# Rotation table by layers, centring and score rows placed anew in the filling, and a new order behind the last unit

## The diff under test

It moves work and renames no buffer of the steady part. In the filling:

- The loads of `WOR`, `w2r` and the raw `M` come behind the second group's input, those of the second bias, `w1r` and `b1r` behind the last group's.
- TensorE runs the second group's input product directly after the first one's, and the column sums of `M` after the third one's. The score rows of tiles 0 to 4 were at steps 1, 2 and 3; now tiles 0, 1 come at step 2, 2, 3 at step 3, and 4, 5 at step 9, each pair in one bank.
- ScalarE runs a small SiLU right behind the decay set-up, and its reads of the set-up products come between the squares.
- GpSimd centres `M` in steps 1 and 2.
- VectorE builds levels 4 to 7 of the rotation table for layer 0 first, for layer 1 between the steps of the filling and in step 4, and for layers 2 and 3 one level per step in steps 5 to 8 and 9 to 12. The constants of the second bias are done in two parts, the bias product of unit 0 comes behind its other products, and the split of the score row goes from step 6 to step 13.

Behind the last unit the lists of all engines are put in another order. `keep_busy` multiplies with `M` instead of the input, 7 products as before.

```diff
-        XSTEP = {1: (0, 1, 2), 2: (3,), 3: (4,), 9: (5,), 10: (6,), 11: (7,), 12: (8,), 13: (9,), 14: (10,), 15: (11,)}
+        XSTEP = {2: (0, 1), 3: (2, 3), 9: (4, 5), 10: (6,), 11: (7,), 12: (8,), 13: (9,), 14: (10,), 15: (11,)}
...
                 if g == 0:
                     sp.dma_start(c6[:, :], c64).then_inc(s_c64, 16)
+                if g == 1:
                     sp.dma_start(WOR[:, :], woutb).then_inc(s_m, 16)
                     sp.dma_start(w2r[:, :], w2n).then_inc(s_w2, 16)
                     sp.dma_start(M[:, :, 0:AW], mraw).then_inc(s_m, 16)
-                if g == 1:
+                if g == 3:
+                    sp.dma_start(b2r[:, :, :], b2b).then_inc(s_b2, 16)
                     sp.dma_start(w1r[:, :], w1d).then_inc(s_w1, 16)
                     sp.dma_start(b1r[:, :], b1).then_inc(s_w1, 16)
-                    sp.dma_start(b2r[:, :, :], b2b).then_inc(s_b2, 16)
-                if g == 3:
...
+            act.activation(JX[:, 0:DEPTH], pol[:, 9, :], ACT.Silu).then_inc(decay, 1)
...
             # VectorE
+            def first_steps():
+                table_level(4, 0, 1)
+                sum_squares(0, sq1, ss1)
+                table_level(5, 0, 1)
+                scale_twice(0)
+                table_level(6, 0, 1)
+                table_level(7, 0, 1)
+                modulate(0)
+                first_h(1)
+
+                scan(0)
+                sum_squares(1, sq1, ss1)
+                demodulate(0)
+                table_level(4, 1, 2)
+                scale_twice(1)
...
             def step(s):
...
-                if s == 1:
-                    ffn_constants()
+                if s == 4:
+                    table_level(7, 1, 2)
+                if 5 <= s < 9:
+                    table_level(s - 1, 2, 3)
+                if 9 <= s < 13:
+                    table_level(s - 5, 3, 4)
                 if GROUPS <= s + 1 < STEPS:
                     sum_squares(s + 1, sq1, ss1)
...
-                if s == LATE0 + 2:
+                if s == 13:
                     score_rows()
...
             # VectorE behind the last unit
             unscore(7)
+            learned(6)
             log_inverse()
+            learned(7)
             select(1)
-            learned(4)
-            learned(5)
-            learned(6)
-            learned(7)
             gate_sum()
...
             # TensorE
             first_h(0)
+            first_h(1)
             mix_columns()
             setup_ffn()
-            column_sums()
-            first_h(1)
-            for s in range(UNITS + 1):
+            first_steps()
+            for s in range(3, UNITS + 1):
                 step(s)
...
+            def first_steps():
+                turn1(0)
+                first_h(2)
+                column_sums()
+
+                mix_in(0)
+                turn1(1)
+                first_h(3)
+
+                turn2(0, 0)
+                mix_in(1)
+                turn1(2)
+                hidden(0)
+                for t in XSTEP[2]:
+                    project_x(t)
...
             # TensorE behind the last unit
             scores(1)
             scores(2)
-            scores(3)
             keep_busy(3)
             mean_sum()
+            turn_q(5)
+            scores(3)
+            keep_busy(1)
             turn_e(0, 0)
             turn_q(6)
```

More of the change, by code:

```diff
@@ L274, in build, with x_bank @@
         LATE_OUTS = (2, 4, 5, 7, 8)
-        XSTEP = {1: (0, 1, 2), 2: (3,), 3: (4,), 9: (5,), 10: (6,), 11: (7,), 12: (8,), 13: (9,), 14: (10,), 15: (11,)}
-        XBANK = {1: bank[6], 2: bank[7]}
+        XSTEP = {2: (0, 1), 3: (2, 3), 9: (4, 5), 10: (6,), 11: (7,), 12: (8,), 13: (9,), 14: (10,), 15: (11,)}
+        XPAIR = {ts[0]: ts for ts in XSTEP.values() if len(ts) == 2}
+        XSECOND = {ts[1]: ts for ts in XPAIR.values()}
+        def x_bank(t):
+            at = HW if t in XSECOND else 0
+            return LB[:, at:at + XW]
         BATCHES = ((0, 4), (4, 8), (8, 12), (12, 16))
@@ L358, in step @@
                     norm(s, ss1, rs1)
-                if s == 0:
-                    centre_m(2)
-                    centre_m(3)
+                if s == 2:
+                    for c in range(1, VC):
+                        centre_m(c)
                 if s + 1 < GROUPS:
@@ L367, in step @@
                     norm(s - 1, ss2, rs2)
+                if s == 1:
+                    centre_m(0)
             def centre_m(c):
@@ L498, in _ @@
             cross(0)
+            rho(0)
             cross(1)
[L500 removed]
+            norm(UNITS + 2, ss1, rs1)
             first_rstd(0)
[L502 to L503 removed]
             rho(1)
@@ L507, in _ @@
             rho(2)
+            carried(0)
             norm(UNITS + 3, ss1, rs1)
             first_rstd(2)
+            carried(1)
             cross(3)
             rho(3)
-            carried(1)
             carried(2)
@@ L521, in _ @@
             gate_level()
+            mix_constants()
             gate()
@@ L577, in input_squares @@
                 act.wait_ge(s_x[g], 16)
+                if g == 1:
+                    act.wait_ge(decay, 2)
+            def input_squares(a, b):
                 for t in range(a, b):
@@ L652, in step @@
                     square(s, (h0_done, s + 1), sq1)
-                if s == 2:
[L654 to L660, removed]
+                ffn = 0 <= s - 2 < UNITS
+                if s + 1 < GROUPS:
+                    input_mean(s + 1)
+                    if s < 2:
+                        input_squares((s + 1) * GT, (s + 2) * GT)
+                if s == 0:
+                    mix_rows()
+                if s == 1:
+                    square(0, (a1, 1), sq2)
+                if s == 2:
+                    input_squares(3 * GT, 3 * GT + 2)
+                    z_out(0)
+                    input_squares(3 * GT + 2, 4 * GT)
+                    square(1, (a1, 2), sq2)
                 if s < UNITS:
@@ L664, in step @@
                     last_z(s)
+                if s == 0:
+                    ffn_out()
+                if s == 1:
+                    column_means()
                 if s >= 3:
@@ L671, in step @@
                     square(s + 1, (a2, s - GROUPS + 2), sq1)
-                if ffn:
+                if ffn and s >= 3:
                     z_out(s - 2)
-                if 0 <= s - 1 < UNITS:
+                if 2 <= s - 1 < UNITS:
                     square(s - 1, (a1, s), sq2)
@@ L746, in _ @@
             z_out(UNITS - 1)
+            scaled(0)
+            scaled(1)
+            last_z(UNITS + 2)
             silu2(UNITS - 1, 0)
             silu2(UNITS - 1, 1)
-            last_z(UNITS + 2)
-            scaled(0)
-            scaled(1)
+            gelu(0)
             x_out(12)
+            gelu(1)
+            square(UNITS + 3, (a2, UNITS), sq1)
             scaled(2)
             scaled(3)
-            square(UNITS + 3, (a2, UNITS), sq1)
-            gelu(0)
+            gelu(2)
             x_out(13)
+            qt_out(0)
+            x_out(14)
+            gelu(3)
             scaled(4)
             scaled(5)
-            gelu(1)
-            qt_out(0)
-            x_out(14)
+            gelu(4)
+            last_z(UNITS + 3)
+            x_out(15)
             scaled(6)
             scaled(7)
[L765 to L768, removed]
             scaled(8)
             scaled(9)
-            gelu(4)
             qt_out(1)
@@ L779, in _ @@
             scaled(13)
-            qt_out(4)
+            qt_out(3)
             gelu(6)
-            qt_out(5)
             gelu(7)
             log_variance()
+            qt_out(4)
             exps(0)
-            exps(1)
+            qt_out(5)
             learned_exp()
             e_out(0)
-            exps(2)
+            exps(1)
+            scaled(14)
+            scaled(15)
             y_out(0)
             e_out(1)
+            qt_out(6)
+            exps(2)
+            y_out(1)
             gate_exp()
[L793 to L796, removed]
+            exps(3)
             e_out(2)
-            exps(3)
+            exps(4)
+            y_out(2)
             qt_out(7)
-            y_out(2)
-            exps(4)
             e_out(3)
+            exps(5)
+            e_out(4)
             y_out(3)
-            e_out(4)
+            e_out(5)
             f_out(0)
+            exps(6)
             y_out(4)
-            exps(5)
             f_out(1)
-            exps(6)
-            e_out(5)
-            f_out(2)
+            exps(7)
             y_out(5)
             e_out(6)
-            exps(7)
             y_out(6)
+            e_out(7)
+            f_out(2)
+            y_out(7)
             f_out(3)
-            e_out(7)
-            y_out(7)
             f_out(4)
@@ L1021, in demodulate @@
                                   ALU.mult).then_inc(w1, 1)
+            def first_steps():
[12 more added lines that the diff above has]
+                scale_twice(1)
+                table_level(5, 1, 2)
+                sum_squares(0, sq2, ss2)
```

(162 more changed lines are left out.)

36 lines of the change are left out of this document (12 added, 24 removed).

## The computation

```python
def attn(x, ...):                       # 4 layers, width 64
    h = x @ Win.T + bin
    for each layer:
        y = silu(layernorm(h, l1w, l1b))
        p = tanh(|phz|) * exp(1j * angle(phz))
        y = real(causal_convolution(y, p ** arange(L)) + lc * p ** (arange(L) + 1))
        h = h + y * scl
        y = silu(layernorm(h, l2w, l2b) @ W1.T + b1)      # 64 -> 256
        h = h + y @ W2.T + b2                             # 256 -> 64
    return layernorm(h, lnl_w, lnl_b) @ Wout.T + bout

def ffn(h, ...):
    query = h @ Wq.T
    scores = (query @ Wr.T) @ (aux_keys @ Wr.T).T / sqrt(48) + log_rel
    top 8 of 128 slots; softmax of query . key / 8 + log_rel over them
    aux = (w @ aux_values) @ Wvd.T @ Wvu.T
    var = variance of h over its columns
    norm_var = log1p(var) / (mean of log1p(var) over all tokens + 1e-6)
    learned = gelu(h @ Wu1.T + bu1) @ Wu2.T + bu2
    u = clip(0.5 * norm_var + 2.5 * sigmoid(learned), 0, 5)
    gate = sigmoid(gate_w1 * clip((u - 0.5) / 1.5, 0, 1) + gate_bias)   # 0 below 0.05
    return h + gate * aux
```

## Where the time went without the edit

| what | value |
|---|---|
| time, median of 2 runs | 211.63 us (210.46 to 212.79) |
| the profiled execution's own time | 212.89 us |
| span of the profiled execution | 210.9 us |
| TensorE busy | 185.2 us, 88% |
| VectorE busy | 152.2 us, 72% |
| ScalarE busy | 110.5 us, 52% |
| GpSimd busy | 84.0 us, 40% |

### One profiled run, no edit

How to read it: one execution, slowest core, us unless ns; L and a number is a source line. 1 busy time by engine, 2 the same in 40 slices (tenths; PEclk the granted TensorE clock), 3 DMA queues, 4 the chain that set the end, 5 groups by cost and what they waited for, 6 DMA issues and landing times.

```text
span 210.9 us, 3676 instructions
## 1 busy us (share of the span) xinstructions
PE 185.2 (88%) x1210; PEld 149.0 (71%) x1210; DVE 152.2 (72%) x475; ACT 110.5 (52%) x280; POOL 84.0 (40%) x142
## 2 busy tenths in 40 slices
PE   0899879558999988899999999999995899887992
PEld 0789779448888878788999888989983345454430
DVE  6798979662776777775666776364999578798772
ACT  2561894932565547666555565535672925555110
POOL 4124542750444404444322444455535604453500
PEclk9999999996999999999999999999999679999998
DMA  6999970000000000000000000000000000004465
GB/s 158 376 401 410 416 306 0 5 0 0 2 5 0 0 3 0 0 0 3 0 0 3 0 0 3 0 0 5 2 0 0 0 3 2 0 0 165 182 233 220
DMA packets 5504, 15.30 MB, mean 73 GB/s; under 512 B 925, under 2 KB 1965, under 8 KB 4462
## 3 DMA queue, kind: packets, MB, share of 16 engines
q1 hardware_dynamic: 5486, 15.07, 19.0%
HBM read 10.87 MB, written 4.19 MB: 71 GB/s over the span
## 4 chain that ended last, share of the span: by engine, by line
PE 59%; DVE 18%; POOL 8%; ACT 7%; issue 5%; DMA 1%; SPq 0%; POOLq 0%; DVEq 0%; ACTq 0%
PE bank L1453 14%; PE bank L1346 8%; PE bank L1438 7%; PE bank L1410 5%; POOL RS L354 4%; PE bank L1560 4%; PE bank L1398 3%; PE bank L1566 3%; DVE Z L980 2%; PE bank L1517 2%; PE bank L1386 2%; ACT XA L581 2%; PE bank L1495 2%; ACT cvst L546 1%; PE bank L1484 1%
## 5 line engine op out<-in xcount | busy, mean ns | idle before, releaser
L354 POOL TENSOR_TENSOR RS<-SS,nhalf 128x4 f32<-128x4 f32 x36 | 43.1, 1207 | 65.4 <-DVE SS L974 65.3
L974 DVE TENSOR_REDUCE SS<-SQ 128x4 f32<-128x260 f32 x36 | 15.1, 421 | 26.3 <-ACT SQ L623 25.4
L1453 PE MATMUL bank<-ffst,HD 128*128 128x128 f32 x256 | 32.8, 284 | 0.0
L1453 PEld LDWEIGHTS bank<-ffst,HD 128*128 128x128 f32 x256 | 31.4, 200 | 0.2
L1346 PE MATMUL bank<-M,XT 128*128 128x226 f32 x128 | 27.7, 361 | 0.0
L647 ACT ACTIVATE HD<-bank,b1r 128x512 f32<-128x512 f32 x32 | 20.3, 684 | 12.3 <-PE bank L1438 12.3
L1346 PEld LDWEIGHTS bank<-M,XT 128*128 128x128 f32 x128 | 23.3, 189 | 3.2 <-issue 3.0
L623 ACT ACTIVATE SQ<-bank 128x256 f32<-128x256 f32 x36 | 13.8, 384 | 18.2 <-PE bank L1453 12.3
L1013 DVE TENSOR_TENSOR_SCAN V<-cvst,U 128x514 f32<-128x514 f32 x16 | 19.5, 1218 | 0.0
L628 ACT ACTIVATE Y<-bank,cvst 128x512 f32<-128x512 f32 x16 | 12.5, 781 | 12.0 <-PE bank L1398 12.0
L1386 PE MATMUL bank<-wcc,XT 128*128 128x128 f32 x128 | 16.8, 294 | 2.0 <-DVE wcc L877 1.1
(11 more groups left out here) (264 smaller groups left out, 339.4 us busy)
## 6 DMA issues: line engine op xcount, KB each, us to landing
XT<-in_xT SPq DMA_DIRECT2D x4, 1024.0 KB, 12.4
X<-in_x SPq DMA_DIRECT2D x4, 1024.0 KB, 14.2
out<-X SPq DMA_DIRECT2D x8, 512.0 KB, 2.8
w1r<-in_w1d SPq DMA_DIRECT2D x1, 516.0 KB, 12.1
lt<-in_late SPq DMA_DIRECT2D x1, 449.5 KB, 19.2
M<-in_mraw SPq DMA_DIRECT2D x1, 448.0 KB
w2r<-in_w2n SPq DMA_DIRECT2D x1, 256.0 KB, 7.4
winr<-in_win SPq DMA_DIRECT2D x1, 254.0 KB, 2.7
```

The costliest lines, as they stand in the source:

```text
L354: pool.tensor_tensor(RS[:, g, :], SS[:, g, :], nhalf[:, :], ALU.pow).then_inc(done, 1)
L974: dve.tensor_reduce(SS[:, g, :], SQ[:, g, :, :], AX.X, ALU.add).then_inc(done, 1)
L1453: last = pe.matmul(HK[g][:, j * P:(j + 1) * P], HD[:, u % 2, a, at:at + P], ffst[:, L, a * P:(a + 1) * P], start=False, stop=True, skip_gr ...
```

## Forecast, written ahead of the run

It took the filling as waiting for inputs, the steady part as TensorE-bound (25.00 of 25 us), the tail as VectorE waits. Terms -4 -1 +1.7 +1 -1.5 +0.7 -2.5 = -5.6 us gave 206.0 us, range 201.5 to 211.0.

## Measured

New time over old: 0.9671, so faster.

The changed kernel takes 204.57 us (median of 11 runs, 202.8 to 219.35), the kernel before 211.06 us (median of 10, 210.29 to 214.4). The ratio is 0.9671 with the 95% interval 0.9626 to 0.9716: about 6.9 us faster. The profiled execution took 204.39 us with a span of 202.6 us; that of before had 210.9 us, so the two traces differ by 8.3 us.

What follows compares the result with a forecast made beforehand.

Steps and rivals of the forecast that it cites:

- The tail's term, 2.5 us: Behind the last unit: gate dot products in VectorE's first wait and the mean ahead of the fourth scores save 2.5 us.
- The filling, 4 us: In the filling: earlier second-group input product, table load in idle time and fewer rotation-table levels queued on VectorE save 4 us.
- The clock in the filling, 1 us: In the filling: matmuls that need not run after an idle stretch save 1 us more.
- What is given back: Steady-part charges: 1.7 us for a score-row product, 1 us for table levels, 0.7 us at step 13.
- the score-row product moved into a full step: One score-row product leaves the filling and joins a TensorE-bound step, on the chain there: costs 1.7 us.
- The table levels: Eight steps carry one more level, about 1 us of VectorE each, ahead of a sum of squares: 1 us charged.
- The split of the score rows: Second bias and score rows leave the chain at step 6: 1.5 us back, 0.7 us charged again at step 13.
- The way to the other side: Table levels delay each sum of squares by 1 us over eight steps, tail only shifts waits: 213 us; slower 0.07.

## Review

### Why the prediction was right in its outcome and wrong about where

The prediction was 206.0 us (201.5 to 211.0) and faster by over 2% with 0.57; measured were 204.57 us, ratio 0.9671 (0.9626 to 0.9716).

**Main cause.** The gain comes mostly from the new order behind the last unit. With that order alone in the old kernel the ratio was 0.9752, with the new filling alone 0.9911; their product is 0.9665. In the traces the tail, the stretch from the second feed-forward product of unit 13 to the last output, fell from 75.86 to 69.69 us. That is 6.17 of the 8.29 us by which the two traces differ, and it took 69.60 us when only the new order was put into the old kernel.

**What in the tail.** Two things. First the clock: in the old kernel TensorE stood for 1.52 and 1.45 us waiting for turned queries, and then ran at half clock (0.50, 1.2 GHz) from 164.8 to 171.7 us, just where the scores and the gate's mean were wanted. Three more filler products (matmuls whose result nobody reads) in these two gaps of the old order took 2.30 us from the tail; three fillers taken out of the new order brought the half clock back, for 10.2 us, and cost 3.33 us. The Trainium skill, "TensorE: Matmul & The Clock Gate", section "What's actually happening", says that the engine is throttled by default and that its activity releases the throttle. The trace agrees: 0.50 behind the two gaps, 1.00 with the fillers in them.

Second the order: with the clock held in both, 73.56 us stand against 69.69. VectorE has the same 57.5 us of work, and what it loses is waiting; 3.13 of these 3.87 us arise up to the gate's mean and 0.74 us behind it. No single move carries them. Putting back only the place of the mean in TensorE's list cost 0.73 us, and only the place of VectorE's last four products for the learned term of the gate 0.24 us. With the lists behind the mean put back the tail grew by 2.77 us, but mostly by a wait of 2.57 us for the gate's exponential that is 0.43 us in the whole old order. The orders ahead of the mean and behind it fit each other; how the gain divides between them stays open.

**The tail's term, 2.5 us: the step that failed.** It was mis-sized, 6.17 us measured. I counted two idle times of VectorE, 1.88 us before the scores and 1.29 us before the mean, and took them for matters of order. The place was right: the two stretches that hold these waits became 4.70 us shorter. But I did not ask why TensorE was late there, though the clock of 0.67 stood on the page, and it alone gave 2.30 us. The two moves that I named as the remedy, dot products for the gate in the first wait and the mean ahead of the fourth scores, are worth 0.24 and 0.73 us when undone one by one, since VectorE waits 1.18 us behind the mean and that wait takes the delay up. The rest comes from the moves together.

**The filling, 4 us.** I had counted 4 us for an earlier input product of the second group, a table load moved into idle time, and levels of the rotation table taken off VectorE's queue. The size was right: the second product of unit 1 starts 4.10 us earlier. The 1.28 us table load went into idle time, and the second group's input product no longer waits behind the column sums. That the sum came out does not show each reason: the table load did not stand on the old kernel's chain, and on the new one a wait for a moved transfer, that of the raw `M` (12.53 us from its issue), and 3.9 us of GpSimd's centring stand instead, which I had not counted. The Trainium skill, "ScalarE: Activation LUTs", section "What ACT_TABLE_LOAD costs", gives about 1283 ns for the load and 1380 ns more for a drain. The load agrees with the trace (1.28 us); a drain does not show in the kernel before, since the first SiLU began at 26.42 us, 0.02 us behind the load's end, and the instruction ahead ended 0.01 us before the load; the measurement decides. Which part of the filling's change gave how much was not tried.

**The clock in the filling, 1 us.** I had counted 1 us for matmuls that no longer run after an idle stretch. This missed: the dip only moved, to 0.77 and 0.89 in the two halves of 40 to 50 us against 0.88 and 0.78 in those of 45 to 55 us. In a trace of nearly the same kernel that had no dip there (only the mean's place put back), unit 13 came 1.37 us earlier; so the size is about that of a missing dip, but the change did not bring it about in its own trace. The clock's gain was real, but in the tail.

**What is given back.** By the places of the steady stage, the score-row product moved into a full step cost 1.54 us (1.7 forecast). The table levels, charged with 1 us, cost nothing: the step from unit 5 to 6 took 5.95 us in both kernels. VectorE did get some 5 us more work, and it went into its idle time. The split of the score rows gave back 0.75 us where it left (1.5 forecast) and cost 1.12 us where it went (0.7 forecast). The 1.5 us rested in part on a misreading: the constants of the second bias, counted with it at step 6, were made in the old kernel at 32 to 35 us, in the filling. In all, the stages up to unit 13 gave 2.12 us, where the terms came to 3.1.

**The way to the other side,** table levels that delay every sum of squares and a tail that only shifts its waits, did not happen in either part.

### What to carry to other kernels

When an engine is late, look at the granted clock of that stretch before blaming the order: here 2.30 of the 6.17 us that the tail gained came from TensorE at half clock, and three filler products in its two gaps took them off. An idle time before one instruction is worth only what the next slack leaves of it: making the gate's mean 1.86 us late cost 0.73 us, as VectorE had 1.18 us to wait right behind it. An order put back in part measures the mixture: a wait of 2.57 us that showed so was 0.43 us in the whole old order. Work that is cut into small parts can cost more busy time (152.2 to 157.5 us here) and still be free where its engine has idle time in every step.

### What the runs showed that I had not expected

- The two parts of the change were independent: the tail took 69.60 us with the old filling and 69.69 with the new one, 75.86 and 75.87 with the old order.
- The clock can fall in more places as the order changes: with the order up to the mean put back and its gaps filled, it fell at about 178.4 us, where neither kernel has a dip.
- Three fillers that hold the clock were worth 2.30 us in the old order and 3.33 us in the new one, with dips of 6.8 and 10.2 us at half clock without them; and at half clock the fillers ahead of the mean took 4.68 us themselves instead of 2.84.
